# Node stages of a graph network in skewed order of parts, norms as wide matmuls with ln and exp, last rows gathered per part

## The chip, the cores and the metric

The kernel runs on one core of a Trainium2 chip. The metric is the device time of one execution in microseconds (us), as the median of three runs. Engines are called PE (TensorE matmuls), PEld (its weight loads), DVE (VectorE), ACT (ScalarE), POOL (GpSimd) and SP (SyncE, which here only issues DMAs).

## The reference

A graph of 3125 nodes with 128 features each and 50000 edges, sorted by destination. Four layers, each followed by a layer norm of `x + layer(x)`. All is float32.

```python
x = _layernorm(x + _L0_gnn_ref(...))   # sum of messages into a GRU cell, layer norm inside
x = _layernorm(x + _L1_gnn_ref(...))   # 8-head attention, gate, graph norm over all nodes, FFN 128-512-128
x = _layernorm(x + _L2_gnn_ref(...))   # softmax aggregation per feature, message norm, linear
x = _layernorm(x + _L3_gnn_ref(...))   # two GAT convolutions of 2 heads with skips
# inside L1, over the whole node axis:
mean = h.mean(axis=0); hc = h - gn_ms * mean; var = (hc * hc).mean(axis=0)
h = hc / jnp.sqrt(var + 1e-05) * gn_w + gn_b
return h + jax.nn.gelu(h @ W1 + b1, approximate=False) @ W2 + b2
# inside L2:
agg = segment_sum(m * a, dst); msg = agg / maximum(norm(agg), 1e-12)
return (node_feats + msg * norm(node_feats)) @ mlp_w + mlp_b
```

## The kernel before

Five **edge stages** e0 to e4 (the GAT layer has two) alternate with five **node stages**, called N0 to N4 here: N0 follows e0, N4 follows e4 and writes the output. An edge stage streams 98 groups of 512 edges: POOL gathers source rows (`edges_gpsimd`, L475, four gathers of 128 rows a group), PE turns them, DVE runs segmented scans, and ACT copies the running sums to `rows_out` and stores them to `out_d[e]` (`e_out` in the profile). The order within an edge stage is a hand-written loop with a ring of four groups.

A node stage begins with `gather_ends` (POOL, L458): for each node the row of its last edge is fetched from `e_out` into `R`, 25 gathers of 128 nodes. It starts after both `stored` semaphores show that all groups are stored. For e1, e3 and e4 it ends with `spread` (POOL, L444), 25 indirect writes of node rows to `e_window`, and for e1 to e4 with `save_table` on SP. Then POOL waits for `table_saved` and begins the next edge stage's gathers.

Nodes lie in 25 tiles of 128, in seven **parts** (`PARTS`): six of four tiles, which is 512 columns or one PSUM bank, and one of a single tile. Every step of a node stage has a name in `STEPS`. `turn(engine, name, b)` makes an engine wait until all earlier steps are done on part b (`part_done[b]`), or on the whole (`whole_done`). So the steps of one part run strictly one after another, and a WHOLE step waits for all parts. `turns` walks one step over all seven parts before the engine's program goes on to its next step: seven instructions of one step form a **sweep**.

```python
        def turns(eng, name):
            for b, (lo, hi) in enumerate(PARTS):
                turn(eng, name, b)
                yield b, slice(lo * P, hi * P), slice(lo, hi)
```

A layer norm (`norm_tensor`, `norm_vector`, `norm_scalar`) takes the mean by a matmul with `avg`, subtracts it on DVE, squares on ACT, sums with 25 narrow matmuls of one column (`node_sums`, L506), takes `Sqrt` on ACT (`roots`, L1428) and the reciprocal on DVE of 128x4 numbers, spreads these with 25 transposes (`spread_nodes`, L514) and multiplies. The degrees are written to `deg_d` at the end of e0 as 3200 single numbers.

Of the kernel before, what the change touches and what calls it, by code (L numbers as in the profile page):

```python
# [33 lines left out]
BF16 = mybir.dt.bfloat16  # L34
# [66 lines left out]

def norm_steps(p):
    return [f"{p}.mean", f"{p}.center", f"{p}.square", f"{p}.var", f"{p}.std", f"{p}.inv", f"{p}.spread",
            f"{p}.scale"]


def gat_steps(p):
    return [f"{p}.terms", (f"{p}.terms_out", 1, WHOLE), f"{p}.ad_row", (f"{p}.spread", 0, None),
# [16 lines left out]
        ("s.deg_out", 1), ("s.live", 1), ("s.minus", 1),  # L125
        ("s.within", 2), ("s.total", 2), ("s.total_out", 1), ("s.run", 1), ("s.end", 1), ("s.end2", 1), ("s.end3", 1),
        ("s.nrun", 1), ("s.nlive", 1), ("s.nlive2", 1), ("s.nlive3", 1), ("s.empty", 1), ("s.empty2", 1),
        ("s.slot", 1), ("s.slot2", 1), ("s.slot3", 1),
        ("mean", 1), ("mean2", 1), ("gb", 1), ("a.wb", 4),
        ("g.att", 4), ("g.comp", 1), ("g.comp_out", 1),  # L130
        ("w.hi", 1), ("w.rest", 1), ("w.mid", 1), ("w.rest2", 1), ("w.lo", 1), ("w.a", 1), ("w.b", 1), ("w.c", 1),
        ("g.bias", 2))]

    + ["e0.ends", "e0.mask", "e0.turn", "e0.turned", "msg", "msg_out", "msg_mean", "r", "r_out", "z", "z_out",
       "hn", "hn_out", "in", "in_out", "n", "h1", "h2", "h3"]
    + norm_steps("ln0") + ["y0a", "y0b", "y0c"] + norm_steps("n0")

    + ["q", "q_row", ("q_spread", 0, None), "k", "k_row", "v", "v_row", ("kv_table", 0, None),
       "skip", "skip_out", ("e1.edges", 0, WHOLE), "e1.ends",
       "a.den", "a.rden", "a.live", "a.norm", "a.turn", "a.turned", "a.gate", "a.gate_out", "a.diff",  # L140
       "a.mix", "a.att", "a.h", "gn.sum", ("gn.all", 1, WHOLE), ("gn.mean", 1, WHOLE), "gn.center", "gn.sq",
       "gn.sqsum", ("gn.var", 1, WHOLE), ("gn.std", 1, WHOLE), ("gn.inv", 1, WHOLE), ("gn.gain", 1, WHOLE), "gn.out"]
    + [f"ffn{c}{o}" for c in range(4) for o in ("", "_out")]
    + ["ffn", "ffn_out", "y1"] + norm_steps("n1")

    + ["x2", "x2_row", ("x2_table", 0, None), "c.sqx", "c.nx", "c.rootx", ("e2.edges", 0, WHOLE), "e2.ends",
       "c.den2", "c.rden", "c.better", "c.better2", "c.norm", "c.mask", "c.turn", "c.turned", "c.sqa", "c.na", "c.roota",
       "c.max", "c.inv", "c.ratio", "c.spread", "c.scaled", "c.feat", "c.mlp", "y2"]
# [3 lines left out]
)  # L152
LOADS = {"src": 16, "dst": 16 * 4, "weights": 16 * 6, "attributes": 16}
# [39 lines left out]
def gnn(nc, t):  # L193
    with ExitStack() as ctx:
# [21 lines left out]
        out_d = {e: dram(f"{e}_out", [EP, KINDS[e]["out"]]) for e in KINDS}  # L216
# [10 lines left out]
        minus_live = sb("minus_live", [P, TILES])  # L227
        slot = sb("slot", [P, TILES], U32)
        last = sb("last", [P, TILES], U32)
# [27 lines left out]
        ea = A[:, 0:RING * GE].rearrange("p (r e) -> p r e", r=RING)  # L257
        ea_parts = A[0:K_ATTR, 0:RING * GE // 2].bitcast(BF16).rearrange("p (r e) -> p r e", r=RING)
# [41 lines left out]
        out_saved = sem("out_saved")  # L300
        TABLES = len(PARTS) * 16
# [93 lines left out]

        def edges_sync(sp, e):
# [50 lines left out]

        def gather_ends(pool, e):
# [1108 lines left out]
```

## Time and profile before

| | |
|---|---|
| median of 3 runs | 3614.96 us (3610.33 to 3615.53) |
| the profiled execution's own time | 3613.35 us |
| its span in the profile | 3611.5 us |
| PE busy / DVE / ACT / POOL | 2354.7 / 2636.9 / 1678.6 / 2372.4 us |
| mean granted TensorE clock | 0.795 of full speed |

A node stage is seen in the profile as a hole in POOL's gathers L475: it starts gathering again only with the next edge stage. PEclk is in tenths of full speed; 0.5 and 1.0 are TensorE's two levels, 1.2 and 2.4 GHz.

### The profile page before, as it was taken

The numbers are of one execution on the slowest core, as the hardware profiler recorded it, in microseconds if no ns is written. First come the engines' busy times: TensorE is split into PE (matmuls) and PEld (weight loads), VectorE is DVE, ScalarE is ACT, GpSimd is POOL, SyncE is SP. The second block draws the span as 40 slices with busy tenths as digits, with TensorE's granted clock in tenths as the row PEclk, the third lists the DMA queues.
The fourth block names the chain that finished last, engine by engine and source line by source line (L and its number), as shares of the span: only waits on it lengthen the run. The fifth ranks groups of instructions, "written<-read, shape, count | busy, mean of one in ns | idle before, by whom it ended". The sixth has DMA issues, their size and how long they took to land. (4 is left out here: it accounts for less than half of the span.)

```text
span 3611.5 us, 61447 instructions
## 1 busy us (share of the span) xinstructions
PE 2354.7 (65%) x14363; PEld 1906.2 (53%) x14363; DVE 2636.9 (73%) x3472; ACT 1678.6 (46%) x3325; POOL 2372.4 (66%) x2164
## 2 busy tenths in 40 slices
PE   2434435699999974766766545776777347777763
PEld 2333332556666642555555435666666346666663
DVE  4344343379999974388888744999999359999993
ACT  2111112346666643376667622666666136666651
POOL 7777752457777751377777526777777277777752
PEclk7555557779999987777788766999999679999986
DMA  7555551358877750266666515888887168888861
GB/s 247 128 129 128 128 104 37 95 176 230 232 233 230 232 148 11 70 190 187 186 183 188 158 34 161 221 222 224 222 223 208 33 199 222 222 222 223 224 178 39
DMA packets 654419, 607.47 MB, mean 168 GB/s; under 512 B 74261, under 2 KB 561079, under 8 KB 653823
## 3 DMA queue, kind: packets, MB, share of 16 engines
q0 software_dynamic: 88336, 220.66, 22.6%
q1 hardware_dynamic: 299070, 213.05, 22.1%
q10 hardware_dynamic: 266928, 172.84, 15.7%
q8 instruction: 28, 0.46, 0.1%
q14 instruction: 57, 0.46, 0.0%
HBM read 423.45 MB, written 183.01 MB: 168 GB/s over the span
## 5 line engine op out<-in xcount | busy, mean ns | idle before, releaser
L475 POOL DMA_INDIRECT rows_in<-e_table,src x1568 | 1789.9, 1142 | 648.0 <-issue 448.1
L1044 ACT ACTIVATE rows_out<-PS 128x512 f32<-128x512 f32 x490 | 291.0, 594 | 603.6 <-PE PS L647 590.4
L930 DVE TENSOR_TENSOR_SCAN den<-rw,den,pw 128x512 f32<-128x512 f32 x388 | 496.2, 1279 | 74.2 <-PE PS L647 73.8
L607 PE MATMUL PS<-W,rows_in 128*128 128x128 f32 x784 | 242.1, 309 | 384.0 <-DVE one_hot L856 172.7
L930 DVE TENSOR_TENSOR_SCAN num<-rw,num,pv 128x512 f32<-128x512 f32 x388 | 490.3, 1264 | 0.0
L1021 ACT ACTIVATE clip<-xd 128x512 f32<-128x512 f32 x784 | 484.3, 618 | 7.7 <-DVE xd L908 6.4
L475 POOL DMA_INDIRECT rows_in<-in_x,src x392 | 391.3, 998 | 127.0 <-issue 118.6
L647 PE MATMUL PS<-W,num 128*128 128x128 f32 x1960 | 371.8, 322 | 39.0 <-ACT rows_out L1044 23.6
L607 PEld LDWEIGHTS PS<-W,rows_in 128*128 128x128 f32 x784 | 120.8, 154 | 428.9 <-DVE one_hot L856 281.5
L847 DVE TENSOR_TENSOR_SCAN num<-marks_b,num,PS 128x512 f32<-128x512 bf16 x97 | 124.1, 1280 | 279.5 <-PE PS L647 279.4
L647 PEld LDWEIGHTS PS<-W,num 128*128 128x128 f32 x1960 | 275.2, 167 | 81.1 <-issue 65.2
L608 PE MATMUL PS<-one_hot,win 128*128 128x128 f32 x1568 | 313.5, 302 | 0.0
L558 PE MATMUL PS<-W,rows_in 128*128 128x128 f32 x392 | 108.4, 432 | 278.4 <-DMA rows_in<-in_x,src 264.4
L608 PEld LDWEIGHTS PS<-one_hot,win 128*128 128x128 f32 x1568 | 279.6, 222 | 0.0
L563 PE MATMUL PS<-W,rows_in 128*128 128x128 f32 x392 | 140.2, 358 | 187.1 <-DMA rows_in<-e_table,src 177.8
L1024 ACT ACTIVATE rw<-clip 128x512 f32<-128x512 f32 x392 | 247.1, 630 | 12.5
L1024 ACT ACTIVATE pw<-clip 128x512 f32<-128x512 f32 x392 | 247.0, 630 | 12.4
L897 DVE TENSOR_TENSOR_SCAN U<-score,U,marks_b 128x512 f32<-128x512 f32 x194 | 248.9, 1283 | 5.2
L585 PE MATMUL PS<-W,rows_in 128*128 128x128 f32 x784 | 251.9, 321 | 0.0
L647 PE MATMUL PS<-W,den 128*128 128x128 f32 x1568 | 248.9, 284 | 0.0
L999 ACT ACTIVATE qx<-PS 128x512 f32<-128x512 f32 x196 | 117.2, 598 | 250.4 <-PE PS L608 142.3
L458 POOL DMA_INDIRECT R<-e_out,last x125 | 118.3, 947 | 173.2 <-issue 147.7
(248 smaller groups left out, 4860.7 us busy)
## 6 DMA issues: line engine op xcount, KB each, us to landing
marks_b<-marks_d SPq DMA_DIRECT2D x294, 256.0 KB
win<-e_window SPq DMA_DIRECT2D x1176, 64.0 KB
e_out<-rows_out ACTq DMA_DIRECT2D x196, 268.0 KB
e_out<-rows_out ACTq DMA_DIRECT2D x98, 512.0 KB
e_out<-rows_out ACTq DMA_DIRECT2D x98, 272.0 KB
e_out<-rows_out ACTq DMA_DIRECT2D x98, 256.0 KB, 2.6
rows_in<-e_table,src POOLq DMA_INDIRECT x1568
A<-in_ea SPq DMA_DIRECT2D x98, 256.0 KB
```

The source lines that it names most:

```text
L475: pool.indirect_dma_start(rows_in[:, x.r, j, 0:k], None, table_d[e], bass.IndirectOffsetOnAxis(ap=src[:, c:c + 1], axis=0)).then_inc(SEM[e ...
L563: pe.matmul(o, rows_in[:, x.r, j, 0:D], w("ident"), start=True, stop=False, is_transpose=True)
L585: pe.matmul(o, rows_in[:, x.r, j, at:at + D], w("ident"), start=True, stop=False, is_transpose=True)
L607: pe.matmul(o, rows_in[:, x.r, j, D:2 * D], w("ident"), start=True, stop=False, is_transpose=True)
L608: mm = pe.matmul(o, win[:, x.r, j, :], one_hot[:, s, j * P:(j + 1) * P], start=False, stop=True)
L647: mm = pe.transpose(bank(first_bank + k)[:, j * P:(j + 1) * P], x[:, j * P:(j + 1) * P], w("ident"))
L847: nc.vector.tensor_tensor_scan(num[:, s, :], flag_b[:, x.r, :], bank(V_BANK + s), init, ALU.mult, ALU.add).then_inc(SEM[e, "num"], 1)
L897: nc.vector.tensor_tensor_scan(U_IN[x.r], a, flags, init, ALU.max, ALU.add).then_inc(SEM[e, "u"], 1)
L930: nc.vector.tensor_tensor_scan(out[:, s, :], rw[:, s, :], x, init, ALU.mult, ALU.add).then_inc(SEM[e, n], 1)
L1021: nc.scalar.activation(clip[:, n, :], xd[:, s, :], ACT.Relu, scale=sign).then_inc(SEM[e, "clipped"], 1)
L1024: nc.scalar.activation(out[:, s, :], clip[:, n, :], ACT.Exp, scale=-1.0).then_inc(SEM[e, "weights"], 1)
L1044: nc.scalar.activation(rows_out[:, s, :, 0:D], bank(b).rearrange("p (c d) -> p c d", d=D), ACT.Copy).then_inc(SEM[e, "evac"], 1)
```

## The change

**Order.** The node steps run in a `wave`: part b is `LAG` = 4 steps behind part b-1, and each engine's program takes at every position of the wave its steps of all parts that are under way. The numbers of positions are 63 in N0, 36 and 46 in N1 (before and after the graph norm, which stays WHOLE), 52 in N2, 36 in N3 and 38 in N4.

**Norms.** `norm_steps` is now center, centered, square, var, log, inv, scale: PE subtracts the mean by a matmul with `cen` (identity minus average), the variance is a full-width matmul with `avg`, and ACT takes `Ln(var + eps)` and `Exp(-0.5 x)` of 128x512 in place of root, reciprocal and spreading. In N1 and N2 the last linear layer is folded with `cen` ahead of time (`weights_tensor`, during the gather of e0).

**Last rows.** For e2, e3 and e4 `gather_ends` waits per part, on counts that `groups_vector` works out from the degrees; POOL loads these counts (`ends_known`) after its last source gather. `part_done` is still raised in a loop behind all 25 gathers. Nodes without edges read blank rows, so the masking steps fall away. The degrees are written as 25 rows (`deg_row`); `hn` is worked out during the gather of e0; the first marks of the next edge stage are loaded early (`first_loads`); the arrays `e_out` share one tensor, `sums_d`.

```diff
+        def wave(first, last):
+            names = PART_STEPS[PART_STEPS.index(first):PART_STEPS.index(last) + 1]
+            for v in range(len(names) + LAG * (len(PARTS) - 1)):
+                for b, (lo, hi) in enumerate(PARTS):
+                    if 0 <= v - LAG * b < len(names):
+                        yield names[v - LAG * b], b, slice(lo * P, hi * P), slice(lo, hi)
...
         def gather_ends(pool, e):
-            for s in range(2):
-                pool.wait_ge(SEM[e, "stored", s], 16 * PAIRS)
+            early = e in ("e2", "e3", "e4")
...
+            if early:
+                even, odd = ends_known(pool)
+            else:
+                for s in range(2):
+                    pool.wait_ge(SEM[e, "stored", s], 16 * PAIRS)
+            for b, (lo, hi) in enumerate(PARTS):
...
+                if early:
+                    pool.wait_ge(SEM[e, "stored", 0], even[b])
+                    pool.wait_ge(SEM[e, "stored", 1], odd[b])
+                for i in range(lo, hi):
                     pool.indirect_dma_start(R[:, i, 0:k], None, out_d[e], bass.IndirectOffsetOnAxis(
...
-        def norm_tensor(pe, p, x, c, q):
-            linear(pe, f"{p}.mean", [(w("avg"), x)])
-            node_sums(pe, f"{p}.var", q, w("avg", 0, 1))
-            spread_nodes(pe, f"{p}.spread", 1)
...
+            for name, b, c, tiles in wave("c.den2", "e3.h_out"):
+                if name == "c.turn":
+                    turn_tiles(pe, name, b, tiles, R[:, :, 0:D])
+                elif name == "n2.center":
+                    linear(pe, name, b, c, [(cen[:, :], X), (w("mlp"), A)])
+                elif name == "n2.var":
+                    linear(pe, name, b, c, [(w("avg"), C)])
+                elif name == "e3.terms":
+                    graph_terms(pe, "e3", b, tiles, X, 0)
+                elif name == "e3.h":
+                    row_linear(pe, name, b, tiles, X, w("g1"))
...
-            def norm_scalar(p, c, q):
-                one(f"{p}.square", q, c, ACT.Square)
-                roots(f"{p}.std", 0, bias=eps[:, 0:1])
...
+            def norm(name, b, c, q, **bias):
+                what = name.split(".")[1]
+                if what == "square":
+                    one(name, b, q[:, c], PN[:, c], ACT.Square, **bias)
+                elif what == "log":
+                    one(name, b, q[:, c], PN[:, c], ACT.Ln, bias=eps[:, 0:1])
+                elif what == "inv":
+                    one(name, b, q[:, c], q[:, c], ACT.Exp, scale=-0.5)
```

The steps of N2 in their new order are c.den2, c.rden, c.better, c.better2 | c.agg, c.sq, c.na, c.max | c.inv, c.ratio, c.root, c.scaled | c.turn, c.feat, n2.center, n2.centered | n2.square, n2.var, n2.log, n2.inv | n2.scale, e3.terms, e3.terms_out, e3.ad_row | e3.as_row, e3.h, e3.h_row, e3.h_out; the bars stand every four steps.

ACT in N2, before, from the reciprocal roots of the denominators (`S<-S`) to the roots of the norm (`ns<-PS,eps`):

```order
L1416 ACT_TABLE_LOAD
L1416 ACTIVATE S<-S 128x512 x6
L1416 ACTIVATE S<-S 128x128
L1416 ACTIVATE A<-PS 128x512 x6
L1416 ACTIVATE A<-PS 128x128
L1416 ACTIVATE B<-A 128x512 x6
L1416 ACTIVATE B<-A 128x128
L1428 ACT_TABLE_LOAD
L1428 ACTIVATE ns<-PS 128x4 x6
L1428 ACTIVATE ns<-PS 128x1
```

ACT in the middle of N2, now: the square of the norm (`C<-PS,col`), the square of the denominators (`S<-R`), of the sums (`A<-R,tiny`), the reciprocal root (`S<-S`), the logarithm (`C<-PS,eps`), a root (`ns<-ns`) and the exponential (`C<-C`), each of another part:

```order
L1640 ACTIVATE C<-PS,col 128x512
L1640 ACTIVATE S<-R 128x512
L1640 ACTIVATE A<-R,tiny 128x512
L1640 ACT_TABLE_LOAD
L1640 ACTIVATE S<-S 128x512
L1640 ACT_TABLE_LOAD
L1640 ACTIVATE C<-PS,eps 128x512
L1640 ACT_TABLE_LOAD
L1640 ACTIVATE ns<-ns 128x4
L1640 ACT_TABLE_LOAD
L1640 ACTIVATE C<-C 128x512
```

Where two table loads served three sweeps, there are four of them to one part's set of steps. In the whole program there are 90 table loads now and 13 before; of the 90, 22 stand in N0, 27 in N1, 26 in N2 and 14 in N4.

PE in N0, before, from the matmuls for the first norm's mean to the rows of q, k and v:

```order
L483 MATMUL PS<-B,W 128x512 x6
L483 MATMUL PS<-B,W 128x128
L506 MATMUL PS<-W,C 128x1 x25
L514 MATMUL PS<-W,ns 128x128 x25
L483 MATMUL PS<-A,W 128x512 x6
L483 MATMUL PS<-A,W 128x128
L506 MATMUL PS<-W,C 128x1 x25
L514 MATMUL PS<-W,ns 128x128 x25
L490 MATMUL PS<-W,X 128x128 x75
```

PE in the middle of N0, now (`C,W` is a variance, `A,cen` and `B,cen` are centerings, `X,W` with `S,W` a gate, `W,R` the turning of a new part's sums, `A,W` its messages):

```order
L553 MATMUL PS<-C,W 128x512
L553 MATMUL PS<-B,cen 128x512
L553 MATMUL PS<-X,W 128x512
L553 MATMUL PS<-S,W 128x512
L567 MATMUL PS<-W,R 128x128 x4
L553 MATMUL PS<-S,W 128x512
L553 MATMUL PS<-X,W 128x512
L553 MATMUL PS<-S,W 128x512
L553 MATMUL PS<-A,W 128x512
L553 MATMUL PS<-C,W 128x512
L553 MATMUL PS<-A,cen 128x512
```

The narrow matmuls and the transposes of the norms are gone, and steps that lay whole sweeps apart are now neighbours, on different parts.

POOL around N2, before, with the source gathers of e2 and e3, the last rows and the spreading:

```order
L475 DMA rows_in<-e_table,src 128x128 x392
L458 DMA R<-e_out,last 128x256 x25
L444 DMA e_window<-C,slot 3328x128 x25
L475 DMA rows_in<-e_table,src 128x256 x392
L458 DMA R<-e_out,last 128x134 x25
```

And now:

```order
L545 DMA rows_in<-e_table,src 128x128 x392
L502 TENSOR_LOAD stored_even
L502 ISA x14
L502 TENSOR_LOAD stored_odd
L502 ISA x14
L527 DMA R<-sums_d,last_e 128x256 x25
L494 DMA e_window<-C,slot 3328x128 x25
```

Two small tables are loaded into registers between the last source gather and the first gather of last rows.

## Rows read from the trace of the kernel before

**Rows 1.** The head of the page.

```profile
span 3611.5 us, 61447 instructions
```

**Rows 2.** Busy time by stretch: N0, N2, e3, N3; (x) counts instructions.

```profile
core 0: us, PE busy (x) PEld busy (x) DVE busy (x) ACT busy (x) POOL busy (x), PEclk, DMA share, GB/s
...
578.00:705.50 127.50, 100.92 (x441) 67.48 (x440) 56.25 (x105) 49.23 (x88) 24.03 (x26) 0.83 0.13 41
...
2104.00:2210.00 106.00, 59.52 (x303) 51.99 (x303) 49.88 (x115) 24.46 (x53) 24.38 (x26) 0.64 0.15 48
2210.00:2817.00 607.00, 421.97 (x3136) 391.33 (x3136) 573.19 (x711) 358.38 (x785) 461.33 (x393) 0.90 0.78 214
...
2848.00:2918.00 70.00, 27.87 (x200) 27.65 (x200) 24.09 (x59) 8.73 (x16) 24.68 (x26) 0.65 0.23 72
```

**Rows 3.** POOL in order of time, around N2 and N3.

```profile
2043.46 1.44 POOL L475 DMA_INDIRECT rows_in<-e_table,src  x1 [0.30 <-issue]
...
2072.48 0.95 POOL L458 DMA_INDIRECT R<-e_out,last  x1 [27.57 <-issue]
...
2177.99 1.05 POOL L444 DMA_INDIRECT e_window<-C,slot  x1 [74.63 <-DVE C L1369]
...
2209.97 0.98 POOL L475 DMA_INDIRECT rows_in<-e_table,src  x1 [0.30 <-issue]
...
2789.07 1.20 POOL L475 DMA_INDIRECT rows_in<-e_table,src  x1 [0.30 <-issue]
...
2846.75 0.94 POOL L458 DMA_INDIRECT R<-e_out,last  x1 [0.30 <-issue]
```

**Rows 4.** In order of time behind e0: DMA issues and DVE.

```profile
526.07 0.39 SPq L1144 DMA_DIRECT2D deg_d<-deg  x1
...
541.86 0.23 DVE L796 TENSOR_TENSOR gat_bias<-W 128x1 f32<-128x1 f32 x2
...
543.96 0.94 POOL L458 DMA_INDIRECT R<-e_out,last  x1 [25.19 <-DMA e_out<-rows_out]
...
560.01 1.89 DVE L1243 TENSOR_TENSOR R<-R,live 128x512 f32<-128x512 f32 x3 [17.93 <-POOLq L463]
```

**Rows 5.** SP at the start of e3, a register load between two issues.

```profile
2211.32 0.35 SPq L420 DMA_DIRECT2D marks_b<-marks_d  x1
2213.50 1.92 SPq L428 DMA_DIRECT2D win<-e_window  x4
```

**Rows 6.** DVE's first WHOLE step of N3 and of N4, and the last writes.

```profile
2850.22 0.21 DVE L1384 TENSOR_TENSOR s<-R 128x50 f32<-128x50 f32 x1 [40.75 <-POOLq L463]
...
3556.51 0.21 DVE L1384 TENSOR_TENSOR s<-R 128x50 f32<-128x50 f32 x1 [41.15 <-POOLq L463]
...
3603.95 5.07 SPq L1163 DMA_DIRECT2D out<-R  x7
```

**Rows 7.** ACT: a table load with its next instruction, and a sweep of squares.

```profile
587.02 1.28 ACT L1416 ACT_TABLE_LOAD   x1
588.31 1.26 ACT L1416 ACTIVATE B<-PS,col 128x512 f32<-128x512 f32 x2
...
1485.91 3.47 ACT L1416 ACTIVATE C<-X 128x512 f32<-128x512 f32 x7
```

**Rows 8.** PE: a full-width sweep at full clock.

```profile
611.92 5.54 PE L483 MATMUL PS<-S,W 128*128 128x512 f32 x14
```

**Rows 9.** POOL's first gathers of e1 and e2, and DVE in N1.

```profile
705.46 0.98 POOL L475 DMA_INDIRECT rows_in<-e_table,src  x1 [0.30 <-issue]
...
1371.39 0.17 DVE L1284 TENSOR_SCALAR s<-R 128x8 f32<-128x8 f32 x1 [1.51 <-POOLq L463]
...
1407.28 0.16 DVE L1308 TENSOR_REDUCE col<-part_sum 128x1 f32<-128x7 f32 x1
...
1416.55 3.09 DVE L1318 TENSOR_SCALAR C<-S,col,W 128x512 f32<-128x512 f32 x7
...
1496.39 0.94 POOL L475 DMA_INDIRECT rows_in<-e_table,src  x1 [127.18 <-ACT ns L1428]
```

More of the change, by code:

```diff
@@ L134 @@
[L134 to L138, printed above, removed]
+        ("g.bias", 2),
+        ("s.part", 2), ("s.before_part", 1), ("s.group", 1), ("s.half", 1), ("s.even", 1), ("s.next_group", 1),
+        ("s.half2", 1), ("s.odd", 1))]
@@ L142 @@
-       "gn.sqsum", ("gn.var", 1, WHOLE), ("gn.std", 1, WHOLE), ("gn.inv", 1, WHOLE), ("gn.gain", 1, WHOLE), "gn.out"]
+       "a.den", "a.rden", "a.norm", "a.turn", "a.turned", "a.gate", "a.gate_out", "a.d1", "a.d2", "a.sum", "a.h",
+       "gn.sum", ("gn.all", 1, WHOLE), ("gn.mean", 1, WHOLE), "gn.sq",
+       "gn.sqsum", ("gn.var", 1, WHOLE), ("gn.std", 1, WHOLE), ("gn.inv", 1, WHOLE), ("gn.gain", 1, WHOLE),
+       ("gn.shift", 1, WHOLE), "gn.out"]
     + [f"ffn{c}{o}" for c in range(4) for o in ("", "_out")]
-    + ["ffn", "ffn_out", "y1"] + norm_steps("n1")
@@ L300, in gnn @@
         out_saved = sem("out_saved")
+        blank_rows = sem("blank_rows")
         TABLES = len(PARTS) * 16
@@ L462, in gather_ends @@
                 pool.wait_ge(moved[b], 16 * (hi - lo) * moves[0])
+                turn(pool, f"{e}.ends", b)
                 pool.sem_inc(part_done[b], 1)
@@ L522, in structure_tensor, with graph_sum @@
+        def graph_sum(pe, e, b, tiles, x_in, weight):
+            turn(pe, f"{e}.sum", b)
+            for i in range(tiles.start, tiles.stop):
+                o = PN[:, i * P:(i + 1) * P]
+                pe.matmul(o, weight, x_in[:, i * P:(i + 1) * P], start=True, stop=False)
+                mm = pe.matmul(o, R[:, i, 0:D], w("ident"), start=False, stop=True)
+            mm.then_inc(part_done[b], 1)
         def structure_tensor(pe):
@@ L1230, in _, with two, one @@
         @block.vector
         def _(dve):
-            def two(name, out, x, y, op):
-                for b, c, _ in turns(dve, name):
-                    nc.vector.tensor_tensor(out[:, c], x[:, c], y[:, c], op).then_inc(part_done[b], 1)
+            def two(name, b, out, x, y, op):
+                turn(dve, name, b)
+                nc.vector.tensor_tensor(out, x, y, op).then_inc(part_done[b], 1)
+            def one(name, b, out, x, first, second, op0, op1):
+                turn(dve, name, b)
+                nc.vector.tensor_scalar(out, x, first, second, op0, op1).then_inc(part_done[b], 1)
@@ L1255, in _, with step @@
+            def step(name):
+                turn(dve, name)
+                return nc.vector
             structure_vector(dve)
@@ L1452, in _ @@
+            edges_scalar(act, "e1")
+            for name, b, c, tiles in wave("a.den", "gn.sum"):
+                if name == "a.turned":
+                    one(name, b, A[:, c], PN[:, c])
+                elif name == "a.gate_out":
+                    one(name, b, S1[:, c], PN[:, c], ACT.Sigmoid)
+            for name, b, c, tiles in wave("gn.sq", "gn.sqsum"):
+                if name == "gn.sq":
+                    one(name, b, B[:, c], A[:, c], ACT.Square, bias=col[:, 5:6])
             turn(act, "gn.std")
@@ new lines, in _ @@
+            edges_scalar(act, "e2")
+            for name, b, c, tiles in wave("c.den2", "e3.h_out"):
+                n = tiles.stop - tiles.start
+                if name == "c.den2":
+                    one(name, b, S1_rows[:, tiles, :], R[:, tiles, D:2 * D], ACT.Square)
+                elif name == "c.rden":
+                    one(name, b, S1_rows[:, tiles, :], S1_rows[:, tiles, :], ACT.Abs_reciprocal_sqrt)
+                elif name == "c.sq":
+                    one(name, b, A_rows[:, tiles, :], R[:, tiles, 0:D], ACT.Square, scale=-1.0,
+                        bias=tiny[:, 0:1])
+                elif name == "c.root":
+                    one(name, b, ns[:, 2, tiles], ns[:, 4, tiles], ACT.Sqrt)
+                elif name.startswith("n2."):
+                    norm(name, b, c, C, **({"bias": norm_bias[:, 2:3]} if name == "n2.square" else {}))
+                elif name == "e3.h_row":
+                    rows_of(name, b, tiles, R)
```

808 lines of the change are left out of this document (498 added, 310 removed).

## The prediction

> **What bounds the kernel now.** I read the page first for the span of 3611.5 us [rows 1], then busy time by stretch, then the engines in order of time where they stand still. The stretches [rows 2] show two kinds of time. In an edge stage (2210 to 2817) DVE is busy for 573.19 of 607 us: it is bound by its scans. The change leaves the loops of the edge stages as they are, so I take nothing from them. In a node stage no engine is near full: in 578 to 705.5 PE is busy for 100.92 of 127.5 us, in 2104 to 2210 the busiest engine has 59.52 of 106, in 2848 to 2918 27.87 of 70. The engines take turns there, since each walks one step over all parts before its next. POOL's own order [rows 3] shows the frame of such a stage: last source gather of e2 at 2043.46, first gather of last rows at 2072.48, spreading from 2177.99, next source gathers from 2209.97. The 25 spreads take 32.0 us, 1.28 each, and a gather of last rows 0.94 us and 0.30 to the next, 1.25.
>
> **The start of each node stage.** N0: `deg_d` is written from 526.07 as single numbers, and the last stores land with it; the first gather of last rows waits until 543.96 [rows 4]. As 25 rows the write is short, and I put the gather at 531, 13 us earlier. It doesn't set the end alone: now DVE has folding and `groups_vector` to do, and PE `hn`. DVE's list of small weights ended at 542 before [rows 4]; I add `cen`, two copies there and two back of 128x640 in all, small ones, nine tiny steps for the counts at 0.2 us each, and the time that PE takes between them, and let the wave begin at 552.5, against 560.01 for the first step before [rows 4].
>
> N2: part by part the last rows can be fetched from 2044.9 on. First come two register loads on POOL. POOL shows none before; SP shows one between 2211.32 and 2213.50 [rows 5], so I take 2 us each, 4 in all, between 0 and 8. Then 24 gathers at 1.25 us run until 2079, past the 2072.5 at which the last store lands. The flags of the parts are raised behind the last gather in POOL's program, but its sequencer runs ahead of its engine: the first DVE step came at 560.01, while the engine took 25 gathers from 543.96 on, 31 us [rows 4]. So parts 0 to 3 are released at about 2073, the others at 2077 to 2083 in time for their turn. The wave begins at 2073. N3 and N4 open with WHOLE steps that need all parts. Last source gather of e3 at 2789.07 [rows 3], done at 2790.3, with 4 us of loads and 24 x 1.25 the 25th gather is issued at 2824.3, later than the last store. Before, it was issued at 2846.75 [rows 3], and DVE's step came at 2850.22 [rows 6], 3.5 us behind. So that step comes at 2827.8 now, 22.4 us earlier, and in N4 (3556.51 before, [rows 6]) by as much, at about 3534.
>
> **Prices.** ACT: a sweep of seven squares takes 3.47 us [rows 7], which is 0.6 us a full part with its gap, and from PSUM 0.6 to 0.7. A table load takes 1.28 [rows 7]. DVE: three full parts take 1.89 [rows 4], 0.6 each, 0.7 from PSUM; I take 0.35 for rows of `terms`. PE: a sweep of full-width matmuls takes 5.54 us [rows 8], 0.86 for 512 columns at full clock; at half clock twice that. The trace has no `Ln` at 128x512; it costs between the square and twice it, and I take the square.
>
> At the table loads a rule is to be weighed. After the load at 587.02 the next instruction starts at 588.31 [rows 7]: 1.28 us and no gap. The Trainium skill (ScalarE: Activation LUTs, What ACT_TABLE_LOAD costs) adds a drain of 1380 ns to every load. By that rule the 77 further loads would cost an estimated 106 us more of ACT's time than by the row. The row decides, and the sum goes by 1.28.
>
> **The waves.** Four positions are one round: in a round every part under way takes four steps, and the rounds of a stage number a quarter of its steps plus six. I let a round last as long as its busiest engine, or the chain of one part through four steps with its hand-overs (0.1 to 0.2 us each) if that is more.
>
> N2, one full part, by groups of four steps (ACT / DVE / PE): 1.26/1.2/0; 0.63/1.4/0; 0.17/1.0/0; 0/1.4/2.6; 1.9/0/0.86; 0/1.1/1.2; 0.6/1.05/0.86. With all in work ACT has 4.5 us and four loads, 5.1; with gaps 9.5. Rounds: 4.5, 3.5, 4, 5.5, then three of 9.5, two of 7.5 (no reciprocal root any more, three loads), 6, 4.5, 2.5, 1.5. That is 76; I add 4 for PE at half clock and take 80. It ends at 2153, the table lands, and e3 gathers from 2157, against 2209.97. The spreading lies inside: 5 us a part are less than a round. Gain 53.
>
> N0: PE has 12.9 us a part (15 widths of 0.86), 80 in all; ACT 8.2 a part and 22 loads, 81 in all; DVE 53. Rounds: 4.5, 5.5, 6.5, 6.5, 8, 9, 9.5, 9, 9, 9, 8.5, 7.5, 6.5, 5.5, 3, 1.5: 109. From 552.5 to 661.5; e1 gathers from 664.5, against 705.46 [rows 9]. Gain 41.
>
> N1: last rows are not fetched early; the last part comes at 1371.39 as before [rows 9]. The sum over all nodes stood at 1407.28 behind eight sweeps of DVE; now twelve steps of the last parts follow, about 12 us with PE at half clock: 1383, 24 earlier. Between it and `gn.out` (1416.55) nothing much changes. The second wave: ACT 5.9 a part and 25 loads, 75 in all; PE 10.6 a part, 66. Rounds 3.5, 4, 8, 9.5, 11.5, 12, 11, 10, 9, 5.5, 2.5, 1: 87.5, where before 79.8 passed until e2's first gather at 1496.39 [rows 9]. So this wave loses 8. Gain 16.
>
> N3: the WHOLE steps, some fifteen of 0.2 us with their hand-overs, stay; I take 5.7 us for them, and the wave begins at 2833.5. DVE 3.4 a part, PE 3.8 at full clock and 7.5 at half. Nine rounds, 4.5, 5, four of 6, 4, 3, 1: 41.5. POOL's spreads, 5 us a part, fit. The table and e4's gathers at 2877, against 2918, the end of the stretch in [rows 2]. Gain 40. N4: wave from 3539.5; rounds 4.5, 4.5, five of 6.4, 5.5, 4.5, 1: 52, of which ACT's 14 loads and three passes a part (5.1) set the middle; I take 54 for a cold PE, and 3.5 for the last write, as the old end lies behind 3603.95 plus most of its 5.07 [rows 6]: 3597. Gain 15.
>
> Sum: 41 + 16 + 53 + 40 + 15 = 165. 3611.5 - 165 = 3446.5 of span; the profiled execution took 3613.35, 1.85 more than its span, so 3448. The median of the runs is 1.6 above it: 3450.
>
> **Rivals.** (A) The rounds overlap: an engine behind in one round catches up in the next. Then a wave is its busiest engine plus a short fill: 93, 83, 75, 36, 45 for the five long waves, 332 where I have 372: 3410. For it: in order, yet steps of different parts don't wait for each other. Against: the parts meet on ACT between two loads.
>
> (B) Table loads sit in the chain. Without loads my rounds sum to 89 + 74 + 57 + 41.5 + 42 = 304; with all 88 loads of the waves laid bare, 113 us, 417 in place of 372: 3495. For it: `log` and `inv` follow each other and each needs its own load. The Trainium skill's rule (ScalarE: Activation LUTs, Table sets: the hidden batching unit) is to batch by set, and the wave does the opposite; that rule speaks for this rival.
>
> (C) The early gathers don't come early, because POOL's loads or counts wait for the last store: 12 us in N2 and 22 in each of N3 and N4 are lost, 57: 3507.
>
> (D) Slower. The engines move in lockstep: since every step of a part waits for the one before, and engines take steps in a fixed order, each waits for the others' last step. With no overlap the waves are the sum of all busy time: 214, 155, 144, 56, 86, which is 655, 282 more than 372: 3730. It decides from the point where 165 of these 282, six tenths of the overlap, are lost. Against it: the parts are four positions apart, so a late step has neighbours of six other parts to run ahead of.
>
> **How the numbers follow.** Forecast (3425 to 3475) 0.48; A 0.2; B 0.17; C 0.06; between these and the old time 0.04; no change 0.01; D 0.04. The time is that of the forecast, 3450. The range 3392 to 3508 leaves out D, the rest of C and the ends of A and B, near 0.15. A change under 0.2%, 7 us, can't be told from none by these runs. Faster 0.95, same 0.01, slower 0.04.
>
> **What would show it.** e1's first source gather 41 us earlier than 705.46; from e2's last source gather to e3's first 113 us in place of 166.5; 90 table loads of 1.28 us each, followed at once; ACT busy for some 100 us more; DVE's first WHOLE step in N3 22 us sooner behind e3's last source gather; edge stages as long as now, 607 us for e3. I am wrong if the stretch from `gn.out` to e2's first gather is shorter than before, if POOL's register loads take more than 4 us, or if an edge stage changes by over 5 us.

## The result and the profile after

| | before | after |
|---|---|---|
| median of all runs | 3612.64 us (3607.37 to 3615.53, 4 runs) | 3490.62 us (3486.92 to 3494.86, 4 runs) |
| ratio of the runs | | 0.9664, 95% interval 0.9647 to 0.9681 |
| span of the profiled execution | 3611.5 us | 3493.0 us |

The kernel became 3.4% faster. The forecast was 3450, the range 3392 to 3508. In the spans the gain is 118.5 us, where 165 were forecast.

POOL in order of time gives each stage its length, as in [rows 3, 9]: from the last source gather of one edge stage to the first of the next. POOL after, at the same places:

```profile
518.08 0.94 POOL L545 DMA_INDIRECT rows_in<-in_x,src  x1 [0.30 <-issue]
...
533.22 0.94 POOL L527 DMA_INDIRECT R<-sums_d,last_e  x1 [14.21 <-DVE z L950]
...
685.67 0.98 POOL L545 DMA_INDIRECT rows_in<-e_table,src  x1 [4.12 <-DMA e_table<-R]
...
1466.51 0.94 POOL L545 DMA_INDIRECT rows_in<-e_table,src  x1 [120.45 <-DMA e_table<-R]
...
2016.19 1.34 POOL L545 DMA_INDIRECT rows_in<-e_table,src  x1 [0.30 <-issue]
2017.83 1.43 POOL L527 DMA_INDIRECT R<-sums_d,last_e  x1 [0.30 <-issue]
...
2050.15 0.94 POOL L527 DMA_INDIRECT R<-sums_d,last_e  x1 [0.41 <-POOLq L533]
...
2142.40 0.98 POOL L545 DMA_INDIRECT rows_in<-e_table,src  x1 [1.95 <-DMA e_table<-R]
...
2721.17 1.55 POOL L545 DMA_INDIRECT rows_in<-e_table,src  x1 [0.30 <-issue]
...
2811.65 0.99 POOL L545 DMA_INDIRECT rows_in<-e_table,src  x1 [0.30 <-issue]
```

Read off the same way in both traces:

| stage | before | after | gain | forecast |
|---|---|---|---|---|
| N0 | 187.6 | 167.6 | 20.0 | 41 |
| N1 | 189.4 | 183.4 | 6.0 | 16 |
| N2 | 166.5 | 126.2 | 40.3 | 53 |
| N3 | 128.6 | 90.5 | 38.1 | 40 |
| N4, to the end | 116.5 | 104.2 | 12.3 | 15 |
| edge stages, all five | 2819.5 | 2817.7 | 1.8 | 0 |

Every stage went the way that was forecast, and N0, N1 and N2 gave less. The busy time by stretch, beside [rows 2], shows the waves of N0 and N2, the edge stage e3, and N3:

```profile
core 0: us, PE busy (x) PEld busy (x) DVE busy (x) ACT busy (x) POOL busy (x), PEclk, DMA share, GB/s
554.00:686.00 132.00, 98.61 (x279) 54.14 (x279) 56.02 (x102) 78.00 (x113) 33.23 (x35) 0.85 0.13 43
2056.00:2142.00 86.00, 55.66 (x167) 35.73 (x167) 43.64 (x104) 58.94 (x77) 24.68 (x25) 0.62 0.17 58
2142.00:2755.00 613.00, 415.70 (x3136) 382.90 (x3136) 573.56 (x711) 356.62 (x784) 485.86 (x417) 0.91 0.80 214
2761.00:2812.00 51.00, 32.64 (x200) 31.26 (x200) 24.78 (x58) 8.39 (x15) 25.61 (x26) 0.77 0.29 97
```

In these stretches the busiest engine is now busy for 75% of the time in N0, which is PE, and for 69% in N2, which is ACT; before it was PE with 79% and 56% [rows 2]. DVE works in e3 as long as before. Where the rest of a wave goes shows in N0's tail. First ACT, over one round and the start of the next; it waits at 653.34 and 663.48 for PE's rows of q:

```profile
653.34 0.60 ACT L1640 ACTIVATE C<-PS 128x512 f32<-128x512 f32 x1 [3.11 <-PE PS L560]
654.18 1.28 ACT L1640 ACT_TABLE_LOAD   x1 [0.25 <-PE PS L553]
655.48 0.94 ACT L1640 ACTIVATE C<-PS,eps 128x512 f32<-128x512 f32 x2
656.44 1.28 ACT L1640 ACT_TABLE_LOAD   x1
657.74 0.83 ACT L1640 ACTIVATE C<-C 128x512 f32<-128x512 f32 x2
658.47 0.67 ACT L1640 ACTIVATE B<-PS,W 128x512 f32<-128x512 f32 x1
659.04 0.58 ACT L1640 ACTIVATE R<-PS 128x512 f32<-128x512 f32 x1
659.52 0.59 ACT L1640 ACTIVATE C<-PS 128x512 f32<-128x512 f32 x1
663.48 0.60 ACT L1640 ACTIVATE C<-PS 128x512 f32<-128x512 f32 x1 [3.37 <-PE PS L560]
664.32 1.28 ACT L1640 ACT_TABLE_LOAD   x1 [0.25 <-PE PS L553]
```

Then PE in the same round. It waits for ACT's copy `R<-PS` of 659.04, which is the copy of the first half of keys and values (`kv0_row`), since the second half goes into the same bank:

```profile
655.88 1.03 PE L575 MATMUL PS<-W,X 128*128 128x256 f32 x4
659.77 2.04 PE L575 MATMUL PS<-W,X 128*128 128x256 f32 x4 [2.86 <-ACT R L1640]
661.61 1.77 PE L560 MATMUL PS<-W,X 128*128 128x128 f32 x8
```

A round is 10.14 us here (654.18 to 664.32). PE stands for 2.86 of it behind ACT's second table load and the passes that follow, and then ACT stands for 3.37 behind PE. Neither is full: they wait for each other in turn.

The clock has a part in it too. The same four matmuls of keys and values took 1.03 us at 655.88 and 2.04 at 659.77, right behind PE's wait. Around them the granted clock was:

```profile
core 0: us, PE busy (x) PEld busy (x) DVE busy (x) ACT busy (x) POOL busy (x), PEclk, DMA share, GB/s
653.00:659.70 6.70, 3.91 (x15) 2.02 (x13) 1.82 (x4) 6.07 (x10) 3.82 (x4) 1.00 0.32 110
659.70:663.00 3.30, 3.23 (x11) 2.90 (x12) 0.86 (x2) 0.41 (x1) 0.00 (x0) 0.50 0.06 20
663.00:669.90 6.90, 3.58 (x15) 2.17 (x15) 0.98 (x2) 5.71 (x8) 4.14 (x4) 0.99 0.30 106
```

So the matmuls for which ACT stands run at the lower level, and its wait is longer for it. With two positions between parts (e12 below) the tail of N0 has the full clock, and the eight matmuls of the rows of q took 1.05 us in place of 1.77:

```profile
649.50 1.97 PE L575 MATMUL PS<-W,X 128*128 128x256 f32 x8 [1.68 <-ACT R L1642]
651.30 1.05 PE L560 MATMUL PS<-W,X 128*128 128x128 f32 x8
```

From these rows I estimate that the lower level makes this round some 1.7 us longer (1.0 of keys and values, 0.7 of q).

### The profile page after: what moved, and what is told of

The parts are those of the page before. It is cut to its first block, busy times and chain, and to the rows that moved or that the text cites. A ratio compares the mean times of both kernels' runs of the same rounds, so it can differ in the third digit from the quotient of the medians.

```text
span 3493.0 us, 60661 instructions
## 1 busy us (share of the span) xinstructions
PE 2341.7 (67%) x13960; PEld 1835.1 (53%) x13960; DVE 2630.1 (75%) x3444; ACT 1799.0 (52%) x3416; POOL 2382.9 (68%) x2164
## 4 chain that ended last, share of the span: by engine, by line
DMA 27%; PE 23%; POOL 13%; issue 10%; ACT 4%; DVE 2%; ACTq 1%; SPq 0%; POOLq 0%; DVEq 0%
DMA sums_d<-rows_out 26%; POOL rows_in L545 11%; PE PS L683 5%; PE PS L684 3%; PE PS L745 3%; PE PS L728 3%; PE PS L676 3%; POOL R L527 2%; PE PS L553 2%; DMA rows_in<-e_table,src 2%; ACT rows_out L1180 1%; ACT L1640 1%; PE PS L662 1%; ACT C L1640 1%; PE PS L661 1%
## 5 line engine op out<-in xcount | busy, mean ns | idle before, releaser
L545 POOL DMA_INDIRECT rows_in<-in_x,src x392 | 390.1, 995 | 128.5 <-issue 118.5
L705 PEld LDWEIGHTS PS<-W,rows_in 128*128 128x128 f32 x784 | 118.7, 151 | 390.5 <-DVE one_hot L985 220.6
L706 PE MATMUL PS<-one_hot,win 128*128 128x128 f32 x1568 | 303.5, 296 | 0.0
L706 PEld LDWEIGHTS PS<-one_hot,win 128*128 128x128 f32 x1568 | 272.4, 217 | 0.0
L661 PE MATMUL PS<-W,rows_in 128*128 128x128 f32 x392 | 139.7, 356 | 189.4 <-DMA rows_in<-e_table,src 173.7
L1154 ACT ACTIVATE rw<-clip 128x512 f32<-128x512 f32 x392 | 247.1, 630 | 12.5
L656 PEld LDWEIGHTS PS<-W,rows_in 128*128 128x128 f32 x392 | 70.3, 217 | 286.6 <-DMA rows_in<-in_x,src 230.8
```

The lines of the kernel that those rows point to most:

```text
L545: pool.indirect_dma_start(rows_in[:, x.r, j, 0:k], None, table_d[e], bass.IndirectOffsetOnAxis(ap=src[:, c:c + 1], axis=0)).then_inc(SEM[e ...
L656: mm = pe.transpose(V[:, j * P:(j + 1) * P], rows_in[:, x.r, j, 0:D], w("ident"))
L661: pe.matmul(o, rows_in[:, x.r, j, 0:D], w("ident"), start=True, stop=False, is_transpose=True)
L705: pe.matmul(o, rows_in[:, x.r, j, D:2 * D], w("ident"), start=True, stop=False, is_transpose=True)
L706: mm = pe.matmul(o, win[:, x.r, j, :], one_hot[:, s, j * P:(j + 1) * P], start=False, stop=True)
L1154: nc.scalar.activation(out[:, s, :], clip[:, n, :], ACT.Exp, scale=-1.0).then_inc(SEM[e, "weights"], 1)
```

## The experiments

Lengths of the node stages in us, read off as above from one profiled execution of each kernel. The medians are of four runs or more, but e6, e9, e10 and e11 ran once:

| kernel | N0 | N1 | N2 | N3 | N4 | sum | median us | table loads |
|---|---|---|---|---|---|---|---|---|
| before | 187.6 | 189.4 | 166.5 | 128.6 | 116.5 | 788.6 | 3612.64 | 13 |
| after (LAG 4, Ln and Exp) | 167.6 | 183.4 | 126.2 | 90.5 | 104.2 | 671.9 | 3490.62 | 90 |
| e1 sweeps | 170.1 | 176.7 | 134.0 | 109.1 | 89.6 | 679.5 | 3500.94 | 17 |
| e2 late rows | 168.9 | 184.2 | 138.7 | 115.4 | 128.4 | 735.6 | 3555.12 | 90 |
| e3 no loads for norms | 139.2 | 172.8 | 111.8 | 88.7 | 91.7 | 604.2 | 3422.63 | 18 |
| e4 one function a norm | 146.7 | 172.0 | 101.5 | 90.5 | 93.5 | 604.2 | 3426.12 | 50 |
| e5 sweeps, one function | 158.2 | 174.3 | 123.3 | 106.3 | 84.9 | 647.0 | 3469.94 | 14 |
| e6 sweeps, other wait | 169.1 | 178.6 | 129.9 | 106.5 | 89.6 | 673.7 | 3496.71 | 17 |
| e7 flags by part | 166.6 | 176.0 | 114.9 | 92.2 | 104.4 | 654.1 | 3474.09 | 90 |
| e8 e4, e7, early e1 rows | 145.6 | 150.0 | 93.3 | 90.8 | 93.1 | 572.8 | 3432.90 | 50 |
| e9 as e8, LAG 2 | 134.7 | 135.3 | 94.2 | 86.0 | 82.7 | 532.9 | 3360.02 | 36 |
| e10 as e8, LAG 3 | 142.0 | 157.0 | 98.7 | 86.7 | 84.3 | 568.7 | 3420.23 | 46 |
| e11 as e8, LAG 6 | 164.2 | 203.9 | 115.7 | 107.5 | 104.9 | 696.2 | 3537.12 | 52 |
| e12 after with LAG 2 | 148.8 | 168.6 | 107.6 | 85.7 | 95.3 | 606.0 | 3429.51 | 82 |

### e1: the skew taken away

```diff
-LAG = 4
+LAG = 0
```

> The changed kernel with LAG = 0: all steps, norms and early last rows stay, but each step is again taken over all seven parts before the next (17 table loads in place of 90; a wait is added between the small matmuls of one part's attention terms and the copy of the part before, since they share a PSUM bank). Theory 1, the skew carries the gain of the node stages: the early last rows are worth about 59 us of the 118 in the profiled spans, the skew most of the rest, so 3530 to 3560. Rival, the skew gives nothing any more because its table loads eat what its overlap brings, and the wide norms and early rows are the whole gain: 3480 to 3500. By stage: N2 from the last source gather of e2 to the first of e3 is 126.2 us in the changed kernel; theory 1 wants over 140, the rival 120 to 130.

Measured: 3500.94 us, ratio to before 0.9703 (0.9676 to 0.9730), against 0.9664 for the changed kernel. The intervals overlap. Theory 1 fell: by itself the skew brings next to nothing over sweeps of the same steps. It wins 8 us in N2, 19 in N3 and 3 in N0, and loses 7 in N1 and 15 in N4. The 134.0 us of N2 lie between what theory 1 and its rival wanted. ACT in the sweeps, in N0, has two loads for fourteen passes, where the skewed order has two for two or four:

```profile
624.76 1.28 ACT L1642 ACT_TABLE_LOAD   x1
626.06 3.83 ACT L1642 ACTIVATE C<-PS,eps 128x512 f32<-128x512 f32 x7
629.90 1.28 ACT L1642 ACT_TABLE_LOAD   x1
631.20 3.43 ACT L1642 ACTIVATE C<-C 128x512 f32<-128x512 f32 x7
```

### e2: the last rows late again

```diff
-            early = e in ("e2", "e3", "e4")
+            early = False
```

> The changed kernel with the last rows of e2, e3 and e4 fetched only when all groups are stored, as before. Between the last source gather and the first step behind the last rows N2 was shortened by 11.1 us, N3 by 24.2; N4 should be as N3. If these lie on the path in full: 11 + 24 + 24 = 59 slower than the changed kernel, 3550. Rival, they are partly hidden, since the wave is held by something else at its start: 3510 to 3530.

Measured: 3555.12, ratio to before 0.9848 (0.9818 to 0.9877). N2 is 12.5 us longer, N3 24.9, N4 24.2: 61.6 in the stages, 59 were expected. The early rows count in full.

### e3: the norms without table loads

```diff
-                    one(name, b, q[:, c], PN[:, c], ACT.Ln, bias=eps[:, 0:1])
+                    one(name, b, q[:, c], PN[:, c], ACT.Identity, bias=eps[:, 0:1], scale=0.0)
...
-                    one(name, b, q[:, c], q[:, c], ACT.Exp, scale=-0.5)
+                    one(name, b, q[:, c], q[:, c], ACT.Copy, scale=5e4)
```

> The changed kernel with the logarithm and the exponential of the norms replaced by two operations of the same shape that need no table of their own (a copy of eps and a multiplication of it: every norm multiplies by 0.5, so the results are no norms). 18 table loads are left of 90; every other instruction stays. 72 loads of 1.28 us are 92 us of ACT. Theory 1, as forecast: loads count only where ACT is the busiest of a round, which was half of them: 3440 to 3460, and the wave of N0, 129 us now, falls to 110 to 115. Rival B, all loads lie in the chain: 3400, N0's wave under 105. Rival, the loads are hidden and the waves are long for another reason (PE's clock, hand-overs): over 3475.

This kernel leaves out the logarithm and the exponential of each norm, so its results are wrong and only its time counts. Measured: 3422.63, ratio 0.9481 (0.9450 to 0.9511). The node stages lose 67.7 us, 28.4 of them in N0, for 72 loads or 92.4 us. That is 73% of the time of the loads, and it includes all that follows from their absence. PE's clock is part of that: the 279 matmuls of N0's wave took 85.7 us at a clock of 0.95, where those of the changed kernel took 98.6 at 0.85:

```profile
core 0: us, PE busy (x) PEld busy (x) DVE busy (x) ACT busy (x) POOL busy (x), PEclk, DMA share, GB/s
556.00:657.60 101.60, 85.70 (x279) 45.82 (x279) 55.07 (x100) 51.53 (x92) 33.06 (x32) 0.95 0.17 55
```

N0 as a stage is 139.2; its wave, 129 before, comes to about 101. That wave is what rival B expected, and the whole lies halfway between B's 3400 and theory 1's 3440 to 3460.

### e4: one function in place of two

```diff
-                elif what == "log":
-                    one(name, b, q[:, c], PN[:, c], ACT.Ln, bias=eps[:, 0:1])
-                elif what == "inv":
-                    one(name, b, q[:, c], q[:, c], ACT.Exp, scale=-0.5)
+                elif what == "rsqrt":
+                    one(name, b, q[:, c], PN[:, c], ACT.Abs_reciprocal_sqrt, bias=eps[:, 0:1])
```

> The changed kernel with Ln and Exp of each norm replaced by one Abs_reciprocal_sqrt of variance + eps, so a norm has six steps in place of seven, 50 table loads are left of 90, and 39 ACT instructions less. By theory 1 (half of the loads exposed, 26 us, and a quarter of a round of about 10 us less in each of the five waves that have a norm, 12 us): 3450 to 3460. If loads are hidden: 3475 to 3485. If all are exposed: 3420 to 3430.

Measured: 3426.12, ratio 0.9496 (0.9467 to 0.9524): 67.7 us less in the node stages, where 40 loads (51 us) and the exponentials of five norms (about 20 us) went away. The sum fits the case in which all of it lies on the path, but that is not shown: each norm also has one position less in its wave, and the clock is higher. N2, 126.2 us before this edit and 101.5 after it, first without and then with it:

```profile
core 0: us, PE busy (x) PEld busy (x) DVE busy (x) ACT busy (x) POOL busy (x), PEclk, DMA share, GB/s
2016.20:2142.40 126.20, 67.68 (x220) 45.49 (x220) 61.95 (x125) 77.62 (x109) 51.86 (x52) 0.60 0.31 100
1975.70:2077.10 101.40, 50.20 (x225) 32.93 (x223) 61.94 (x126) 59.79 (x91) 52.52 (x51) 0.75 0.38 124
```

How much each of the four (loads, exponentials, positions, clock) brings, no run tells apart.

### e5 and e6: is it the loads that ate the skew?

```diff
             if name == f"{e}.terms_out":
                 turn(dve, name, b)
+                for s in part_done[b:]:
+                    dve.wait_ge(s, PART_BEFORE[name])
```

e5 joins LAG = 0 and e4's edit, with this wait; e6 is LAG = 0 with this wait and Ln and Exp.

> Both edits at once: every step over all seven parts (LAG = 0) and one Abs_reciprocal_sqrt per norm. It asks what the skew is worth where loads are few. In sweeps a norm loses one sweep of Exp (3.9 us) and its load, five norms, 26 us: 3475 from the 3501 of the sweeps, by either theory. Against the skewed kernel with Abs_reciprocal_sqrt (3426): if the table loads ate what the skew brings, the skew is worth about 50 us here, where it was worth some 10 with Ln and Exp. If the skew is worth little in itself, this kernel is at 3440 or below. The wait between the attention terms of two parts is here one wait of DVE for all parts, since it cost time in the first run of sweeps.

> The sweeps with Ln and Exp once more, with the copies of the attention terms waiting for the small matmuls of all parts, in place of the wait put between them before. N2 and N3 should be 3 to 5 us each shorter than in the first run of sweeps (134.0 and 109.1); then the sweeps and the skew are within 5 us of each other in the whole span. If N3 stays at 109, the wait was not its cost.

Measured: e5 3469.94, ratio 0.9596 (0.9573 to 0.9620), and e6 3496.71 in one run. The node stages of the sweeps took 673.7 us with Ln and Exp against 671.9 of the skewed kernel: the skew is worth 1.8 us. With one function they took 647.0 against 604.2: it is worth 43. So what the skew brings by overlap is taken back when each norm has two functions, with 90 loads in place of 50. That it is the loads, and not the longer norm as well, is likely by e3, where leaving out the norms' loads gave the same sum of 604.2; sweeps without any of them were not run. N3, which has no norm, gains 16 us by the skew either way. Moving the wait between the terms (e6 against e1) gave 4.1 us in N2 and 2.6 in N3.

### e7: flags by part

```diff
             for b, (lo, hi) in enumerate(PARTS):
...
+                if b:
+                    release(b - 1)
+            release(len(PARTS) - 1)
-            for b, (lo, hi) in enumerate(PARTS):
-                pool.wait_ge(moved[b], 16 * (hi - lo) * moves[0])
-                turn(pool, f"{e}.ends", b)
-                pool.sem_inc(part_done[b], 1)
```

`release(b)` waits for the rows of part b and raises its flag.

> The changed kernel with each part's flag raised right behind the gathers of the next part, in place of a loop behind all 25. In N2 ACT is free at 2041 and its first step came at 2050 with the flag; in N1 the first step came 16 us after the first gather of last rows. If the start of the wave counts in full: N1 8 and N2 9 us shorter, 3475. N3 and N4 begin with steps over all parts and stay. Rival: the last part sets the end, since it can't be fetched earlier: N1 and N2 within 3 us, no difference that can be measured.

Measured: 3474.09, ratio 0.9621 (0.9599 to 0.9643). N1 is 7.4 us shorter, N2 11.3, N3 and N4 are as they were to 2 us. The start of the wave counts in full.

### e8: together

e4's and e7's edits, and `early = e != "e0"`. The unwritten tail of `sums_d` is filled with zeros first:

```diff
+            n = 12 * GE * (D + HEADS1)
+            sp.dma_start(sums_d[(FIRST_SUM + EP) * (D + HEADS1) - n:].rearrange("(o n) -> o n", n=P * D),
+                         t["zero"].rearrange("p d -> (p d)").partition_broadcast(n // (P * D))).then_inc(blank_rows, 16)
             turn(sp, "s.save")
```

> The skewed kernel with Abs_reciprocal_sqrt, flags by part, and the last rows of e1 fetched per part too (for that the tail of the shared tensor is filled with zeros in e0, by one more DMA). From 3426: flags 15 in N1 and N2 if they count, and e1's rows as those of e2, 11 to 20 earlier in N1: 3395 to 3405. If only the last part counts, N1 still begins 11 earlier: 3415.

Measured: 3432.90, ratio 0.9507 (0.9491 to 0.9523), no faster than e4 and above the 3395 to 3415 that were expected, though the node stages fell to 572.8 (N1 to 150.0). The edge stage e0 took 552.7 us in place of 514.6. The fill, 51 pieces of 64 KB in one DMA, lies in SP's queue ahead of the marks that e0 needs. From 40 to 60 us it moved 81 GB/s at a DMA share of 0.19 while all engines stood:

```profile
core 0: us, PE busy (x) PEld busy (x) DVE busy (x) ACT busy (x) POOL busy (x), PEclk, DMA share, GB/s
...
40.00:50.00 10.00, 0.00 (x0) 0.00 (x0) 0.00 (x0) 0.00 (x0) 0.00 (x0) 1.00 0.19 81
50.00:60.00 10.00, 0.00 (x0) 0.00 (x0) 0.00 (x0) 0.00 (x0) 0.00 (x0) 1.00 0.19 81
```

From e9 on it is issued behind the degrees, in pieces of 16 KB, and e0 is back at 514.2 to 516.1.

### e9, e10, e11: the lag

```diff
-LAG = 4
+LAG = 2
```

and 3 and 6. At 2 and 3 `graph_terms` waits for `terms_out` of the part before.

> The version with Abs_reciprocal_sqrt, flags by part and early rows for e1, with the zero fill moved behind the degrees (it held up e0 by 38 us ahead of the marks), and LAG = 2. A smaller lag takes fewer rounds to fill and empty, but more steps of different parts stand between two steps of one part on each engine. At LAG 4 the five node stages took 145.6, 150.0, 93.3, 90.8 and 93.1 us. If fill and drain set them, all fall by up to a third of the fill, 5 to 10 us each; if the overlap sets them, N0 and N2 grow. e0 must be back at 514 to 517 in both cases, else the fill still costs.

> The same with LAG = 3: between LAG 2 and LAG 4 in each stage if one of the two effects rules; below both where they balance.

> The same with LAG = 6: three to twelve positions more in each wave. If a round is bound by its busiest engine at LAG 4 already, more lag only lengthens the fill: each stage 5 to 20 us longer, N0 the most. If steps of a part wait for each other at LAG 4, N0 is shorter.

Measured, one run each: 3360.02, 3420.23 and 3537.12; the run of before beside them took 3620.82. LAG 2 takes 40 us from the node stages of LAG 4 (N0 11, N1 15, N3 5, N4 10, and N2 gains nothing), LAG 6 adds 123. The fill was moved between e8 and these, so a part of N0's 11 us may be due to that. LAG 6 went far past the 5 to 20 us a stage that were expected of it, with 54 us in N1 alone; there the granted clock was 0.74 and PE busy for 132.8 us, where e8 had 0.86 and 112.3 for the same work. LAG 3 is not between the others in N1 (135.3, 157.0, 150.0 for LAG 2, 3, 4), so the lag is more than fill and drain. That it also sets which steps of different parts stand side by side is my reading; no run shows it. e9 is the fastest kernel of this study, 7.2% below the run of before beside it, from one run.

### e12: the lag alone

The changed kernel with LAG = 2 and the same wait in `graph_terms`.

> The changed kernel with Ln and Exp as it is, late flags and late rows of e1, and only LAG = 2 in place of 4 (and the small matmuls of one part's attention terms wait for the copy of the part before). 82 table loads are left of 90. With Abs_reciprocal_sqrt, LAG 2 in place of 4 shortened the node stages by 40 us (N0 11, N1 15, N2 -1, N3 5, N4 10) and took 14 loads away. If the shorter lag works by itself, fewer rounds to fill and empty: 30 to 40 faster than the changed kernel, 3450 to 3460. If the loads hold every round, since they are nearly as many: within 15 of it, 3475 to 3490. Worse than 3500 would mean that parts now meet on ACT more often.

Measured: 3429.51, ratio 0.9501 (0.9482 to 0.9521), 1.7% faster than the changed kernel with 82 of its 90 loads still there. It fell beyond both expectations: the node stages are 65.9 us shorter (N0 18.8, N1 14.8, N2 18.6, N3 4.8, N4 8.9). Busy time in N0's wave, three stretches of 10 us each, first of the changed kernel and then of e12:

```profile
core 0: us, PE busy (x) PEld busy (x) DVE busy (x) ACT busy (x) POOL busy (x), PEclk, DMA share, GB/s
645.00:655.00 10.00, 7.35 (x27) 5.16 (x26) 3.62 (x6) 6.62 (x11) 4.63 (x5) 0.83 0.22 75
655.00:665.00 10.00, 7.14 (x25) 5.06 (x24) 2.97 (x6) 6.35 (x11) 3.68 (x5) 0.83 0.23 80
665.00:675.00 10.00, 6.67 (x25) 4.95 (x23) 1.39 (x2) 6.45 (x10) 4.69 (x5) 0.83 0.24 84
```

```profile
core 0: us, PE busy (x) PEld busy (x) DVE busy (x) ACT busy (x) POOL busy (x), PEclk, DMA share, GB/s
605.00:615.00 10.00, 6.98 (x17) 2.77 (x16) 7.91 (x17) 9.86 (x14) 0.00 (x0) 1.00 0.00 0
625.00:635.00 10.00, 7.07 (x33) 4.76 (x32) 5.00 (x9) 9.90 (x16) 4.98 (x6) 1.00 0.08 27
645.00:655.00 10.00, 7.12 (x37) 5.19 (x36) 2.37 (x4) 9.84 (x16) 7.83 (x8) 1.00 0.47 158
```

At LAG 2 ACT is full, 9.8 to 9.9 of 10 us, loads included. At LAG 4 it was busy for 6.4 to 6.6 in this tail, and for 40.5 of 50 us in the middle of the wave (595 to 645). The clock differs as well, 1.00 against 0.83, and over the whole wave PE needed 88.8 us for the 279 matmuls that took 98.6:

```profile
550.00:663.00 113.00, 88.83 (x279) 46.40 (x279) 54.92 (x102) 79.52 (x114) 32.58 (x34) 0.94 0.15 50
```

## Why the prediction was right in sign and range, and its gain too large

**What held.** The time, 3490.62, lies in the range of 3392 to 3508, but outside the forecast's own 3425 to 3475 and next to rival B's 3495. The edge stages together kept their length, and none changed by more than 4.2 us. ACT is busy for 120 us more (1678.6 and 1799.0), forecast 100. The early rows gave what was forecast: DVE's first WHOLE step in N3 comes 37.0 us behind the last source gather of e3 in place of 61.2 [rows 3, 6], 24.2 sooner for 22.4 forecast, and e2 shows that such a gain lies wholly on the path. N0's first gather of last rows came at 533.22, forecast 531. The second wave of N1 lost 9.8 us (from 79.8 to 89.7), forecast 8.

**The loads.** Each of the 90 took 1.28 us and the next instruction began 0.01 to 0.02 us later, as in [rows 7], so the price of 1.28 was right. The Trainium skill (ScalarE: Activation LUTs, What ACT_TABLE_LOAD costs) has a drain of 1380 ns beside it; this trace doesn't agree, the rows above show none. In my rounds 88 loads stood for 68 us (372 less 304), which is 56 for 72 of them; e3, without 72, measured 67.7 less. So my rounds put their effect some 12 us too low. The Trainium skill's rule (ScalarE: Activation LUTs, Table sets: the hidden batching unit) is to batch by set, and it speaks against the skewed order. The runs agree in part: the sweeps with 17 loads are as fast as the skew with 90, but with one function a norm the skew wins in spite of more loads (50 and 14).

**The step that failed: the length of a round.** I let a round last as long as its busiest engine, or one part's chain if that was more. The node stages were to take 788.6 - 165 = 623.6 us and took 671.9, 48 more. Of these, 36 lie in the waves. Forecast and measured they are 112 and 129 in N0, 84 and 92 in N2, 43.5 and 48 in N3, 57.5 and 61.6 in N4 to the end, and 87.5 and 90 in N1's second. The other 12 lie in the starts. The loads alone don't explain the 48: by my rounds the stages without the norms' loads take 568 us, and e3 measured 604.

In N0 I had put the late rounds at 7.5 to 9 us with ACT busy for nearly all of it. From 612.56 on they took 11.5, 8.6, 10.8, 10.7, 10.1 and 9.3, with ACT busy for 79 and 87% of the first two and only 62% of the last. What I left out is that with four positions between parts PE's steps of a round and ACT's steps depend on each other both ways, each engine takes its steps in a fixed order, and so a wait of one is not made up by the other. This is a part of rival D: about an eighth of the overlap that D put at 282 us was lost.

The second term that was too small is PE's clock. I had N0's matmuls at the full clock, 80 us for the stage; in the wave they took 98.6 us at 0.85. In N2 they come to 34.5 us by my prices (5.5 a part), I added 4 for the lower level, and they took 55.7 at 0.62. At 659.77 PE has stood, is at the lower level, and then holds ACT for longer. The waiting and the clock go together: e3, e4 and e12 all have shorter stages N0 and N2 and a higher clock in their waves. No run holds one of them fixed, so their shares stay open. That LAG 2 with the same loads takes 66 us less is shown; that it does so by ending the mutual waits is the likely reading.

**The starts.** N0's wave began with PE at 556.5 and not 552.5: the small steps on the groups ended at 556.35, and the flags wait for them. N2's began 34.0 us behind the last source gather, forecast 29.6. Two terms of this were wrong. The register loads on POOL cost nothing, 4 us were put down: the first gather of last rows follows the last source gather by the usual 0.30. The flags came 16 us behind the first gather in N1 and not here, since POOL's program reaches them only behind the wait of the last part for the last store: ACT was free at 2041.3 and began at 2050.15, as the 25th gather was issued. e7 raises them part by part and gets 11.3 us in N2.

**N1.** The sum over all nodes came at 1368.76, 85.7 us behind the last source gather of e1; before, at 1407.28 [rows 9], it was 100.3 us: 14.6 sooner, forecast 24. I had taken twelve steps of the last part behind its arrival. DVE had a backlog by then: it waited 6.91 us for ACT's first gate, which came behind a table load and PE's matmuls at little more than half clock, and was then busy for 25.0 of the 28.7 us from 1340.3 to 1369. The row at which the wait shows:

```profile
1340.32 0.69 DVE L1466 TENSOR_TENSOR C<-B,A 128x512 f32<-128x512 f32 x1 [6.91 <-ACT S L1640]
```

By raising flags earlier e7 gets 7.4 us of it back.

**The rivals.** A (rounds overlap) needs engines that catch up, which they did not at LAG 4; ACT did so at LAG 2. B is half true: leaving out 72 loads gave 73% of their time, where my own sum had 60% (68 of 113) and B all. A's total for ACT in N1, 75 us, doesn't follow from my figures: 5.9 for each of 6.25 full parts and 25 loads make 69. Only A leans on it. C did not come: the gathers start 1.6 to 1.9 us behind the last source gather.

What stays open: why LAG 3 is worse than LAG 2 and 4 in N1, why LAG 6 costs 123 us, and how much of e12's gain is the mutual waiting, which was read in N0 alone, how much the higher clock that comes with it, and how much the shorter fill.

## What to carry to other kernels

A skewed order can lose what it should bring where two engines wait for each other inside the distance between neighbours. Read whether the busiest engine is full in the middle and the tail of the wave, and which clock PE is granted right behind its waits; and try the distance as a number before trusting it. Count table loads in the order that each engine will see: here one function in place of two was worth as much as leaving out every load of the norms, and made the skew worth 43 us where it had been worth 2. A flag that stands behind a loop of waits is as late as the last of them.

## What the runs showed of the hardware

One DMA of 51 pieces of 64 KB moved 81 GB/s at a DMA share of 0.19 and held what stood behind it in SP's queue: `first_s` was issued at 63.05 us, where the changed kernel issues it at 26.10, and e0 took 38 us more. The edge stage e1 is bound by PE and follows the granted clock from run to run: 597.3 us at 0.96 in the changed kernel, 611.7 at 0.93 in e12, 628.5 at 0.90 in e10, with PE busy for 98% of it. That is why the kernels are compared here by their node stages. The clock differs in these too, as shown above for N0 and N2, and there no run tells cause from consequence. The row of e10:

```profile
662.00:1290.50 628.50, 616.09 (x3210) 389.29 (x3210) 547.35 (x684) 345.00 (x654) 436.24 (x392) 0.90 0.73 212
```
